# A row-normalisation moved from GpSimd to VectorE, a transpose moved to another bank, and a loop in an FFN stage

**Trace summary.** One profiled execution on the slowest core, in us unless ns is written; L12 is line 12 of the kernel. 1 busy time (PEld: TensorE's weight loads), 2 busy tenths in 40 slices (PEclk: granted clock), 3 DMA queues, 4 the chain that ended last, 5 costly groups with the idle time before them and its releaser, 6 DMA issues.

```text
span 577.7 us, 12491 instructions
## 1 busy us (share of the span) xinstructions
PE 486.3 (84%) x3970; PEld 404.6 (70%) x3970; DVE 349.5 (60%) x1226; ACT 315.4 (55%) x675; POOL 201.9 (35%) x429
## 2 busy tenths in 40 slices
PE   1447999899998899975799999999999897599980
PEld 1336777668776588964677877777777687599970
DVE  7886687688775146756587778678678433112203
ACT  2214776677766535553476666575566654245640
POOL 7140002221222222444211112442543657765650
PEclk9998999899999999995799999999999998789995
DMA  6314333242321992004454324234320110222107
GB/s 179 94 37 131 118 101 98 78 129 89 97 66 67 412 364 74 2 1 125 133 184 141 96 63 140 87 101 125 107 72 17 52 46 18 80 83 72 43 19 218
DMA packets 52267, 60.06 MB, mean 104 GB/s; under 512 B 7633, under 2 KB 43354, under 8 KB 50928
## 3 DMA queue, kind: packets, MB, share of 16 engines
q1 hardware_dynamic: 47248, 52.99, 29.3%
q0 software_dynamic: 2272, 4.24, 2.3%
q10 hardware_dynamic: 2688, 2.10, 1.1%
HBM read 30.01 MB, written 29.23 MB: 103 GB/s over the span
## 4 chain that ended last, share of the span: by engine, by line
PE 49%; issue 4%; DVE 4%; ACT 4%; DMA 4%; POOL 3%; SPq 1%; POOLq 0%; ACTq 0%; DVEq 0%
PE ps L1483 6%; PE ps L1536 5%; PE ps L1724 5%; PE ps L1714 5%; PE ps L1519 5%; PE ps L1539 5%; PE ps L1448 2%; PE ps L1450 2%; PE ps L1449 2%; ACT probs L901 2%; PE ps L1677 1%; PE ps L1548 1%; DMA k_blocks<-y_dram 1%; PE ps L1775 1%; DMA k_dram<-qk_parts 1%
## 5 line engine op out<-in xcount | busy, mean ns | idle before, releaser
L901 ACT ACTIVATE probs<-ps 128x512 f32<-128x512 f32 x256 | 146.7, 598 | 81.0 <-PE ps L1539 77.3
L1519 PE MATMUL ps<-k_blocks,q_stacks 128*128 128x256 f32 x512 | 119.4, 317 | 15.9 <-DVE row_max L1135 8.4
L1143 DVE CUSTOM_DVE_ANT_0 ps<-ps,mask_q 128x256 f32<-128x256 f32 x256 | 102.7, 452 | 37.5 <-PE ps L1519 36.6
L1539 PE MATMUL ps<-q_stacks,k_blocks 128*128 128x256 f32 x512 | 106.4, 292 | 1.0 <-DMA q_stacks<-maxT 0.8
L1135 DVE TENSOR_REDUCE row_max<-ps 128x2 f32<-128x512 f32 x128 | 84.3, 687 | 34.5 <-PE ps L1519 33.3
L1539 PEld LDWEIGHTS ps<-q_stacks,k_blocks 128*128 128x128 f32 x512 | 87.5, 190 | 21.0 <-issue 10.5
L1519 PEld LDWEIGHTS ps<-k_blocks,q_stacks 128*128 128x128 f32 x512 | 81.3, 197 | 22.6 <-DVE row_max L1135 12.2
L1483 PE MATMUL ps<-probs,v_aug 128*32 128x256 f32 x1024 | 69.4, 389 | 5.5 <-ACT probs L901 4.5
L763 POOL TENSOR_SCALAR max_split<-row_max 128x16 fp32r<-128x16 f32 x32 | 6.5, 204 | 182.6 <-DVE row_max L1135 79.6
L1536 PE MATMUL ps<-mask_k,neg_mask_eye 128*128 128x512 f32 x128 | 54.3, 424 | 0.4 <-DMA q_stacks<-maxT 0.4
L708 POOL DMA_INDIRECT y_dram<-x_ring x39 | 41.0, 1051 | 25.6 <-ACT x_ring L1000 19.9
(11 more groups left out here) (211 smaller groups left out, 836.7 us busy)
## 6 DMA issues: line engine op xcount, KB each, us to landing
slots_dram<-x_ring SPq DMA_DIRECT2D x1, 10400.0 KB, 29.5
q_stacks<-q_dram SPq DMA_DIRECT2D x32, 256.0 KB
q_dram<-qk_parts SPq DMA_DIRECT2D x16, 384.0 KB, 3.7
k_dram<-qk_parts SPq DMA_DIRECT2D x16, 384.0 KB, 4.0
k_blocks<-k_dram SPq DMA_DIRECT2D x128, 48.0 KB
x_ring<-slots_dram SPq DMA_DIRECT2D x39, 65.0 KB, 2.0
ctx_in<-ctx SPq DMA_DIRECT2D x16, 128.0 KB, 2.2
mask_in<-mask_Bx1xSxS_ik SPq DMA_DIRECT2D x8, 256.0 KB, 3.0
```

The costliest lines, as they stand in the source:

```text
L901: eng.activation(probs[:, n // HPS % 2, n % HPS, :, :].rearrange("p k q -> p (k q)"), ps[:, head_bank(BANKS_T, n)[0], :], ACT.Exp).then_in ...
L1143: last = eng.tensor_tensor_reduce(out=scored, in0=scored, in1=mask_q[1 - r][:, i, :], scale=1.0, scalar=-3.0e38, op0=ALU.add, op1=ALU.max, ...
L1519: mm = eng.matmul(ps[:, bank, i * S:(i + 1) * S], q_stack[r][:, st, i * P:(i + 1) * P], k_blocks[r][:, st, j, :], start=True, stop=True)
L1539: mm = eng.matmul(ps[:, bank, k * S:(k + 1) * S], k_blocks[r][:, st, j, k * P:(k + 1) * P], q_stack[r][:, st, :], start=(l == 0), stop=(l ...
```

**Old kernel.**

- median of 3 runs: 579.48 us (577.55 to 580.63)
- the profiled execution's own time: 579.48 us
- its span: 577.7 us
- TensorE busy (matmul): 486.3 us, 84%
- VectorE busy: 349.5 us, 60%
- ScalarE busy: 315.4 us, 55%
- GpSimd busy: 201.9 us, 35%
- granted TensorE clock, mean: 0.951

**Reference program.**

```python
x = x + _L0_xattn_ref(_layernorm(x), ctx, ctx, ...)
x = x + _L0_ffn_ref(_layernorm(x), w1, conv_w, conv_b, w2)
x = x + _L1_xattn_ref(_layernorm(x), ctx, ctx, mask, ...)
x = x + _L1_ffn_ref(_layernorm(x), router_w, fc1_w, fc2_w)   # 8 experts, top 2

# _L0_ffn_ref
h = bit_linear(x, w1)                     # 128 -> 512
h = depthwise_conv1d(h, conv_w, conv_b)   # 3 taps along the tokens
h = silu(h)
return bit_linear(h, w2)                  # 512 -> 128

def bit_linear(x, w):                     # einsum of
    # x rounded per row to int8 steps of max|x|/127, w rounded to -1, 0, 1 times mean|w|
```

**Change tried.** The steps 2 to 5 of the feed-forward pipeline become a loop of two rounds with two steps each, and GpSimd's part (ln_power) becomes a loop of 8 rounds. ln_apply (the normalisation and the bias) goes from GpSimd to VectorE, where it stands behind the residual of the same batch. The transposes of xn go from bank 6 to the upper half of bank 7 and from behind the output to the middle of the hidden matmuls; ScalarE's copy of them goes ahead of the rounding. Some waits are dropped or replaced by others.

```diff
--- before.py
+++ after.py
@@ -380,7 +380,14 @@
         def ffn_steps(eng, step, before):
 
 
-            for b in range(NB + 1):
+            for b in range(0, 2):
+                if b in before:
+                    before[b]()
+                step(b, b % 2)
+            with eng.Fori(1, NB // 2 - 1) as t:
+                step(t * 2, 0)
+                step(t * 2 + 1, 1)
+            for b in range(NB - 2, NB + 1):
                 if b in before:
                     before[b]()
                 step(b, b % 2)
@@ -417,8 +424,6 @@
                 last = eng.bn_stats(ln_st[:, i, :], x_tile(b, i))
             last.then_inc(s.st, 1)
             hold(eng, s.st, b * 2 + 1)
-            if s is ln_f0 and b > 0:
-                eng.wait_ge(s.xn, b)
             for i in range(NT):
                 last = eng.bn_aggr(ln_mv[:, i, :], ln_st[:, i, :])
             last.then_inc(s.st, 1)
@@ -825,9 +830,8 @@
             attention_gpsimd(eng, 0, "main 0", {-2: constants_and_bias})
             attention_gpsimd(eng, 0, "tail")
             attention_gpsimd(eng, 1, "head")
-            for b in range(NB):
+            with eng.Fori(0, NB) as b:
                 ln_power(eng, ln_f0, b)
-                ln_apply(eng, ln_f0, b, bo[1])
             attention_gpsimd(eng, 1, "main 1")
             moe_gpsimd(eng)
 
@@ -1049,17 +1053,17 @@
 
             def xT_copy(b):
                 eng.wait_ge(ln_f0.xT, b + 1)
-                eng.activation(one(xnT_all, b), ps[:, 6, 0:S], ACT.Copy).then_inc(ln_f0.xs, 1)
+                eng.activation(one(xnT_all, b), ps[:, 7, S:2 * S], ACT.Copy).then_inc(ln_f0.xs, 1)
 
             def step(b, r):
                 if exists(b + 1):
                     ffn_silu(eng, b + 1, 1 - r)
                 if exists(b - 1):
                     int_copy(b - 1)
+                if exists(b - 2):
+                    xT_copy(b - 2)
                 if exists(b):
                     rounding(b)
-                if exists(b - 2):
-                    xT_copy(b - 2)
 
             ffn_steps(eng, step, {NB - 2: lambda: attention_scalar(eng, 1, "head"),
                                   1: lambda: attention_scalar(eng, 0, "tail")})
@@ -1349,6 +1353,8 @@
                     quant_clip(b)
                 if exists(b - 1):
                     residual(b - 1)
+                if exists(b - 1):
+                    ln_apply(eng, ln_f0, b - 1, bo[1])
 
             ffn_steps(eng, step, {NB - 1: lambda: attention_vector(eng, 1, "head"),
                                   1: lambda: attention_vector(eng, 0, "tail")})
@@ -1776,8 +1782,6 @@
                     mm.then_inc(g_ps, 1)
 
             def int_transposes(b):
-                if b > 1:
-                    eng.wait_ge(ln_f0.xs, b - 1)
                 for i in range(NT):
                     eng.wait_ge(g_int, b * 2 * NT + NT + i + 1)
                     eng.wait_ge(gi_sb, b * NT)
@@ -1788,8 +1792,7 @@
 
             def output(b):
                 eng.wait_ge(gi_sb, b * NT + NT)
-                if b > 0:
-                    eng.wait_ge(fx_new, b)
+                eng.wait_ge(ln_f0.xs, b)
                 for i in range(NT):
                     for c in range(FC):
                         mm = eng.matmul(ps[:, 7, i * P:(i + 1) * P], f_intT[:, i, c, :], w2T[:, c, :],
@@ -1797,21 +1800,19 @@
                 mm.then_inc(fy_ps, 1)
 
             def tokens(b):
-                eng.wait_ge(gi_sb, min(b + 2, NB) * NT)
-                if b > 0:
-                    eng.wait_ge(ln_f0.xs, b)
-                xn_transposes(eng, ln_f0, b, 6, 0, (ln_f0.xn, b + 1))
+                xn_transposes(eng, ln_f0, b, 7, S, (ln_f0.xn, b + 1))
 
             def step(b, r):
                 if exists(b - 1):
                     int_transposes(b - 1)
                 if exists(b + 2):
                     ffn_hidden(eng, b + 2, r, 0)
+                if exists(b - 2):
+                    tokens(b - 2)
+                if exists(b + 2):
                     ffn_hidden(eng, b + 2, r, 1)
                 if exists(b - 1):
                     output(b - 1)
-                if exists(b - 2):
-                    tokens(b - 2)
                 if exists(b + 1):
                     act_transposes(b + 1)
```

**Outcome.** Change in run time: +1.2%.

The changed kernel takes 588.44 us (median of 4 runs, 582.30 to 588.76) against 579.65 us for the kernel before (4 runs, 577.55 to 580.63): slower, ratio 1.0124 with a 95% interval of 1.0092 to 1.0156, or about +7 us. All 37 executions of the changed kernel on record lie between 582.30 and 589.44 us, with a median of 586.89 us. The profiled execution took 585.7 us with a span of 583.5 us, 5.8 us over the span of before.

The account below looks back on a forecast made before the run. VectorE's round, about 8.35 us, was to replace TensorE's 7.20 us as the limit: 6 to 7 us lost, about 0.5 us back at the end, 1 to 3 us for loops, together about +8.5 us, giving 588 us (583 to 596).

Parts of the forecast that it names:

- TensorE is the limit of the steady step before: Steady feed-forward steps: TensorE is busy 7.20 us of 7.20 us, no matmul is taken away, so steps can't get shorter.
- VectorE's new round: 4.32 + 1.60 + 2.28 = 8.20 us: Steady steps: row maxima to last clip 4.32, residual and statistics 1.60, new wait, normalisations and bias 2.28 us.
- the 0.44 us taken off: VectorE's clips in each round: the first takes 1.00 us without GpSimd's work in place of 1.44 us beside it.
- About 2.3 us in the first such step, then 1.15 us for each of three to four: Feed-forward steps limited by VectorE: the first starts about 2.3 us later, three to four more lose about 1.15 us each.
- Some of it is absorbed where layer 1's projections come in, and the next round pays it again: Seam with layer 1's attention: rounding there waits for ScalarE anyway and absorbs part of the delay; the next round pays again.
- The end gets 0.5 us back from the faster normalisation: End of the stage: normalising faster gives back about 0.5 us.
- The order of TensorE's work inside a step only decides who waits: Steady feed-forward steps: reordering TensorE's work inside a step only decides who waits; no time of its own was given.
- 1 to 3 us for the loops, with TensorE's pause in mid-step: Looped steps: waits against register values, the branch and TensorE pausing for xn in mid-step add 1 to 3 us.
- 6 to 7 us: Feed-forward pipeline: the loss of the first VectorE-limited step and the three to four after it, some 6 to 7 us.
- +8.5 us: Whole kernel: the forecast's total loss from VectorE's rounds, the end and the loops together, about +8.5 us.

Follow-up runs that it names:

- two repaired forms: The changed kernel with order and bank undone, 584.41 us (ratio 1.0123), and the changed kernel with the normalisation one place later on VectorE, 583.24 us (ratio 1.0109).

**Why the prediction was right.**

The forecast was 588 us (583 to 596), slower; 588.44 us was measured against 579.65 us before. That the two agree within half a us is luck: the four times behind 588.44 us reach from 582.30 to 588.76 us, and the median of all 37 executions is 586.89 us. The main cause is where the normalisation and the bias stand in VectorE's order: ahead of the next batch's row maxima, with a wait for GpSimd in front of them. It made VectorE's round 8.24 to 8.80 us where TensorE had set steps of 6.99 to 7.22 us. With that move alone the stage (from the last residual of layer 0's attention to the last copy of the normalised rows) grew from 68.92 to 74.48 us, and the kernel took 581.25 us beside 577.44 us; with the same instructions one place later in VectorE's order the stage was 68.58 us, and the kernel 576.37 us beside the same 577.44 us.

- **TensorE is the limit of the steady step before (7.20 us busy in 7.20 us), so the steps can't get shorter.** Right: over four rounds TensorE was busy 28.31 of 28.64 us before and 29.46 of 33.76 us after.
- **VectorE's new round: 4.32 + 1.60 + 2.28 = 8.20 us, about 8.35 us with seams.** Right: 8.24 us in the plainest round, from 4.39 us until the last clip is done, 1.56 us until the statistics are done, and 2.29 us from there to the next row maxima, 1.24 us of them waiting for GpSimd. One reading behind the sum was wrong: the 0.44 us taken off for clips that GpSimd doesn't slow down came from a pair of clips at 267.13 us said to run without GpSimd's work, but that pair began during GpSimd's bias add (266.79 to 267.52 us). The size held: with normalisation and bias off GpSimd the pair took 1.01 us. The sum was possible from durations of the kernel before, as the same pair of GpSimd and VectorE work stood at the stage's start there.
- **About 2.3 us in the first such step, then 1.15 us for each of three to four.** Right: 2.36 us, then 1.28 us on average in four rounds (5.12 us), a part of it the loop's. With the move alone it was 2.35 us and 4.01 us in four rounds.
- **Some of it is absorbed where layer 1's projections come in, and the next round pays it again.** Right: the round with the projections is 8.93 us in place of 9.58 us, so none of the loss shows in it. With the move alone the next round, from the last row maxima to the last residual, was 0.97 us longer (8.27 in place of 7.30 us).
- **The end gets 0.5 us back from the faster normalisation.** That gain was there and larger, 1.08 us from the last residual to the last copy (4.67 in place of 5.75 us), but the forecast missed what stands ahead of it: the last residual came 10.00 us behind the last row maxima in place of 7.30 us. From the last row maxima on the end so grew by 1.62 us, from 13.05 to 14.67 us. The diff makes each output wait for the copy of the normalised rows of the batch before. In the steady steps that copy is long done (at 252.51 us, where the output starts at 254.42 us); at the end it isn't, and the last output starts 278.07 us into the span, behind batch 6's normalisation, transposes and copy. With the order and bank undone the end was 13.02 us.
- **The order of TensorE's work inside a step only decides who waits.** Wrong, and the largest miss of reasoning: the new order and its waits alone, with the normalisation still on GpSimd, made the stage 77.46 us and the kernel 8.5 us slower. They close a ring: output, residual and statistics, GpSimd's normalisation, transposes in mid-step, half of the hidden matmuls, next output, 8.11 us round. They also made the end 4.67 us longer. In the changed kernel the quicker normalisation on VectorE shortens this ring and VectorE's round covers it; so it hardly showed in the steady rounds (33.76 us for four of them, 33.40 us with order and bank undone), and the sum held.
- **1 to 3 us for the loops, with TensorE's pause in mid-step.** At or just under the low end: the loops of TensorE, VectorE and ScalarE alone made the stage 1.15 us longer and the kernel not measurably slower (ratio 1.0004, 0.9977 to 1.0032); on top of the moved normalisation all loops, GpSimd's too, are 75.30 - 74.48 = 0.82 us.

The total held also because two terms erred in opposite directions: the loops took less than allowed for, the end took more. The forecast's own terms (6 to 7 us, less 0.5 us, plus 1 to 3 us) add up to 6.5 to 9.5 us; its +8.5 us lies above their middle.

The parts don't add up. Alone they cost 5.56 (normalisation), 1.15 (loops) and 8.54 us (order and bank), together 15.25 us, while the change costs 8.45 us. In the steady rounds two chains of about 8 us beside a third of 7.2 us cost what the longest costs. Taken off one by one from the changed kernel, in this order, they are 2.07 us for order and bank (1.65 us of it at the end), 0.82 us for the loops and 5.56 us for the normalisation. And with the normalisation one place later on VectorE but the new order kept, three of the four rounds were still 7.73 to 7.82 us (the fourth, where the loop closes, 8.45 us), so the order is a second cause that comes up as soon as the first is cured.

What stays open: whole runs of the changed kernel and of its two repaired forms (ratios 1.0124, 1.0123, 1.0109) overlap, so these two gains of 2 to 2.4 us rest on the traces. The changed kernel with the normalisation late and the old order wasn't tried, nor were the new order, the other bank and ScalarE's new order each by itself.

**What to carry to other kernels.**

When work moves to an engine with idle time, sum that engine's whole round in its new order, waits for other engines included; 60% busy says nothing if the wait stands ahead of what the limiting engine needs next. Put work that waits for another engine behind the work that others wait for: with the move alone, one place later took the 5.6 us away. When transposes or copies move, follow the ring they close (who waits for the next output), and look at the last steps by themselves, where a wait that is free in the steady state is exposed; and don't add up costs measured one part at a time.

**What the runs showed of the hardware.**

- VectorE's pair of clips of 128x512 (fp32) took 1.44 us at 243.18 us in the kernel before, where GpSimd's bias add (243.56 to 244.33 us) began ahead of the second clip, and 1.00 us at 260.58 us, where GpSimd stood still; in the changed kernel, with normalisation and bias off GpSimd, the pair took 1.01 us (254.67 to 255.68 us). The Trainium skill, SBUF — State Buffer, section "Who interferes with whom", says that VectorE and GpSimd share a pair of ports, which a tensor_scalar in a two-port mode needs for itself. The first two cases agree; the pair at 267.13 us doesn't show it, as it began during a bias add (266.79 to 267.52 us) and still took 1.00 us, and neither does the pair at 215.47 us, which took 1.01 us though GpSimd was at work on xn from 214.59 to 216.10 us. In the changed kernel the stage's last pair of normalisations took 0.99 us at 282.02 us, where a GpSimd operation on the mask began at 282.06 us, and the pairs before it 0.60 us with GpSimd idle.
- Where the loop closes a round is longer by 0.45 us with the loops alone (7.74 beside 7.29 us), by 0.34 us in the changed kernel (8.80 beside 8.46 us ahead of it; the two behind it took 8.26 and 8.24 us), and by 0.71 us there with the normalisation one place later (8.45 beside 7.74 us). Not every longer round is the loop's: with the move alone, without a loop, the same round took 8.42 us beside 8.08 us. The Trainium skill, Advanced Engine Details and Errata, section "Control Flow Timing", gives about 108 ns for a compare-and-branch; the measured seam, which also holds what the engines wait for each other after it, is three to seven times that, and the measurement decides.
- The granted clock at the end of the stage was 0.50 (1.2 GHz), before and after the change. It fell within the round with the projections, in which TensorE was busy 5.00 of 9.58 us before and 4.54 of 8.93 us after. In the kernel before, two transposes took 0.66 us at the end and 0.39 us at 1.00 (2.4 GHz). As the level at the end is the same in both kernels, it doesn't explain that the end differs.
